# Decoder layer with routed experts: the expert down product from high parts and rests, with the down weights split on the chip for each tile

## The edit

The down product now uses split parts as well. For tile i, ScalarE copies the tile's down weights to the high part (`down_high`, 128 x 1024, fp32r), two tiles ahead, and VectorE subtracts to get the rest (`down_rest`), one tile ahead. The transposed hidden rows are copied by ScalarE to their high part, and VectorE makes their rest. TensorE multiplies four chunks of 128 by three products each, twelve in all with 256 columns: high rows by high and rest weights first, then, after one more wait, rest rows by high weights. The buffers of the silu and of the hidden product become single, and several buffers move.

```diff
@@ -132,8 +132,20 @@
         work = [(0, sb("work0", [P, 1024]))]
         with nc.sbuf_tensor("work1", [P, 3072], F32) as work1:
             work.append((1024, work1))
+
+        down_high, down_rest = [], []
+        with ExitStack() as for_experts:
+            def sb_here(name, shape, dt=F32R):
+                return for_experts.enter_context(nc.sbuf_tensor(name, shape, dt))
+
+            ex_act, ex_hid = sb_here("ex_act", [P, I], F32), sb_here("ex_hid", [P, I], F32)
+            down_high.append(sb_here("down_high0", [P, IC * D]))
+            hidT_high, hidT_rest = sb_here("hidT_high", [P, IC, P]), sb_here("hidT_rest", [P, IC, P])
         sh_high = sb("sh_high", [P, 2, DC * I], F32R)
         feat_high = sb("feat_high", [P, DC, S], F32R)
+        with ExitStack() as for_experts:
+            down_high.append(sb_here("down_high1", [P, IC * D]))
+            down_rest += [sb_here(f"down_rest{par}", [P, IC * D]) for par in range(2)]
         work.append((4096, sb("work2", [P, 4096])))
 
         def view(at, *shape):
@@ -175,9 +187,7 @@
         free, free_rank = sb("free", [P, 2, E]), sb("free_rank", [P, 2, E])
         pad_token, number16 = sb("pad_token", [P, E]), sb("number16", [P, 2], BF16)
         pad_part, index = sb("pad_part", [P, RING]), sb("index", [P, RING], I32)
-        ex_act, ex_hid = view(1024, 2, I), view(2048, 2, I)
-        ex_hidT = view(3072, IC, P)
-        ex_y = view(6656, 2, D)
+        ex_y = sh_act[1].rearrange("p (a d) -> p a d", a=2)
 
         st0, mv0, rs0 = sb("st0", [P, QT, 6]), sb("mv0", [P, QT, 2]), sb("rs0", [P, QT])
         st1, mv1, rs1 = sb("st1", [P, QT, 6]), sb("mv1", [P, QT, 2]), sb("rs1", [P, QT])
...
@@ -597,9 +609,21 @@
             rows_copy(0, 0)
             rows_copy(1, 1)
             act.wait_ge(s_raw[E - 1], 32)
-            def silu(i, par):
+            def silu(i, par, begun=True):
                 act.wait_ge(s_eg, i + 1)
-                nc.scalar.activation(ex_act[:, par, :], bank[1 + par][:, :], ACT.Silu).then_inc(s_eact, 1)
+                if begun:
+                    act.wait_ge(s_ehid, i)
+                nc.scalar.activation(ex_act[:, :], bank[1 + par][:, :], ACT.Silu).then_inc(s_eact, 1)
+
+            def hiddenT_high(i):
+                act.wait_ge(s_ehT, i + 1)
+                nc.scalar.activation(hidT_high[:, :, :], bank[5][:, :].rearrange("p (a b) -> p a b", a=IC),
+                                     ACT.Copy).then_inc(s_ehTc, 1)
+
+            def down_high_of(i, par):
+
+                e = act.value_load(tile_exp[0:1, bass.ds(i, 1)], min_val=0, max_val=E - 1)
+                nc.scalar.activation(down_high[par][:, :], ew_down[:, e, :], ACT.Copy).then_inc(s_dh, 1)
 
             def weigh(i, r, begun):
                 par = r % 2
@@ -609,22 +633,36 @@
                 nc.scalar.activation(ex_y[:, par, :], bank[6 + par][:, 0:D], ACT.Copy,
                                      scale=slot_row[r][:, D + 1:D + 2]).then_inc(s_ey, 1)
 
-            silu(0, 0)
-
-            def step(j, r, last, begun=True):
+            act.wait_ge(s_texp, 1)
+            act.wait_ge(s_dn, 16 * (E - 1))
+            down_high_of(0, 0)
+            silu(0, 0, False)
+
+            def step(j, r, last, begun=True, first=False):
                 i = RING * j + r
                 par = r % 2
                 if last >= 1:
                     silu(i + 1, 1 - par)
+                hiddenT_high(i)
                 if last >= 2:
                     rows_copy(i + 2, par)
+                if first:
+                    down_high_of(1, 1)
                 weigh(i, r, begun)
+                if last >= 2:
+                    down_high_of(i + 2, par)
 
             for r in range(RING):
-                step(0, r, 2, r >= 2)
+                step(0, r, 2, r >= 2, r == 0)
                 if r < IC:
                     last_weights_high(r)
-            with act.Fori(1, SLOT_TILES // RING) as j:
+
+            without_last = (LAST_FROM - 2) // RING
+            with act.Fori(1, without_last) as j:
+                for r in range(RING):
+                    step(j, r, 2)
+            act.wait_ge(s_dn_last, 16)
+            with act.Fori(without_last, SLOT_TILES // RING) as j:
                 for r in range(RING):
                     step(j, r, 2)
             for i in range(SLOT_TILES // RING * RING, SLOT_TILES):
@@ -987,16 +1025,25 @@
             def hidden(i, par):
                 dve.wait_ge(s_eact, i + 1)
                 dve.wait_ge(s_eu, i + 1)
-                tt(ex_hid[:, par, :], ex_act[:, par, :], bank[3 + par][:, :], ALU.mult).then_inc(s_ehid, 1)
-
-            def hiddenT(i):
-                dve.wait_ge(s_ehT, i + 1)
-                nc.vector.tensor_copy(ex_hidT, bank[5][:, :].rearrange("p (a b) -> p a b", a=IC)).then_inc(s_ehTc, 1)
+                tt(ex_hid[:, :], ex_act[:, :], bank[3 + par][:, :], ALU.mult).then_inc(s_ehid, 1)
+
+            def hiddenT_rest(i):
+                dve.wait_ge(s_ehTc, i + 1)
+                tt(hidT_rest[:, :, :], bank[5][:, :].rearrange("p (a b) -> p a b", a=IC), hidT_high[:, :, :],
+                   ALU.subtract).then_inc(s_ehTr, 1)
+
+            def expert_of(i):
+                return dve.value_load(tile_exp[0:1, bass.ds(i, 1)], min_val=0, max_val=E - 1)
+
+            def down_rest_of(i, par):
+                e = expert_of(i)
+                dve.wait_ge(s_dh, i + 1)
+                tt(down_rest[par][:, :], ew_down[:, e, :], down_high[par][:, :], ALU.subtract).then_inc(s_dr, 1)
 
             def index_of(i, r):
 
 
-                e = dve.value_load(tile_exp[0:1, bass.ds(i, 1)], min_val=0, max_val=E - 1)
+                e = expert_of(i)
                 number = slot_row[r][:, D:D + 1]
                 nc.vector.scalar_tensor_tensor(out=pad_part[:, r:r + 1], in0=number, scalar=0.0,
                                                in1=pad_token[:, bass.ds(e, 1)], op0=ALU.is_lt,
@@ -1007,7 +1054,9 @@
 
             def step(j, r, last):
                 i, par = RING * j + r, r % 2
-                hiddenT(i)
+                if last >= 1:
+                    down_rest_of(i + 1, 1 - par)
+                hiddenT_rest(i)
                 if last >= 2:
                     rows_rest(i + 2, par)
                 if last >= 1:
@@ -1016,6 +1065,7 @@
 
             dve.wait_ge(s_texp, 1)
             dve.wait_ge(s_pad, 1)
+            down_rest_of(0, 0)
             hidden(0, 0)
             for r in range(RING):
                 step(0, r, 2)
@@ -1308,14 +1358,24 @@
             def hidden_turn(i, par):
                 pe.wait_ge(s_ehid, i + 1)
                 for c in range(IC):
-                    ins = nc.tensor.transpose(bank[5][:, c * P:(c + 1) * P], ex_hid[:, par, c * P:(c + 1) * P], ident[:, :])
+                    ins = nc.tensor.transpose(bank[5][:, c * P:(c + 1) * P], ex_hid[:, c * P:(c + 1) * P], ident[:, :])
                 ins.then_inc(s_ehT, 1)
 
-            def down(i, par, e):
+            def down(i, par):
+                def chunk_of(w, c):
+                    return w[:, c * D:(c + 1) * D]
+
+                y = bank[6 + par][:, 0:D]
                 pe.wait_ge(s_ehTc, i + 1)
+                pe.wait_ge(s_dr, i + 1)
                 pe.wait_ge(s_ey, i + 1)
-                sum_over(bank[6 + par][:, 0:D], [(ex_hidT[:, c, :], ew_down[:, e, c * D:(c + 1) * D])
-                                                 for c in range(IC)]).then_inc(s_ed, 1)
+                for c in range(IC):
+                    for n, w in enumerate((down_high[par], down_rest[par])):
+                        mm(y, hidT_high[:, c, :], chunk_of(w, c), start=(c == n == 0), stop=False)
+                pe.wait_ge(s_ehTr, i + 1)
+                for c in range(IC):
+                    ins = mm(y, hidT_rest[:, c, :], chunk_of(down_high[par], c), start=False, stop=(c == IC - 1))
+                ins.then_inc(s_ed, 1)
 
             shared(0, False, range(3, IC))
             for t in range(1, B):
@@ -1330,31 +1390,27 @@
 
             pe.wait_ge(s_x3, NT)
 
-            def step(j, r, last, first=False):
+            def step(j, r, last):
                 i = RING * j + r
                 par = r % 2
                 if last >= 1:
                     e_next = expert_of(i + 1)
                     gate(i + 1, 1 - par, e_next)
-                e = expert_of(i)
                 if last >= 2:
                     rows_turn(j + (r + 2) // RING, (r + 2) % RING)
                 hidden_turn(i, par)
                 if last >= 1:
                     up(1 - par, e_next)
-                if first:
-                    pe.wait_ge(s_dn, 16 * (E - 1))
-                down(i, par, e)
+                down(i, par)
 
 
             without_last = (LAST_FROM - 1) // RING
             for r in range(RING):
-                step(0, r, 2, r == 0)
+                step(0, r, 2)
             with pe.Fori(1, without_last) as j:
                 for r in range(RING):
                     step(j, r, 2)
             pe.wait_ge(s_wr, E - 1 + IC)
```

(7 more changed lines are left out.)

## The computation

```python
def _L0_ffn_ref(x, ...):                    # x: (4, 512, 256); 8 experts, 2 for each token, inner size 512
    ...
    g = jax.nn.silu(jnp.einsum('th,ehi->tei', xf, gate_w))
    u = jnp.einsum('th,ehi->tei', xf, up_w)
    combined = jnp.einsum('tei,eih,te->th', g * u, down_w, w)     # w: routing weight, zero for all but two experts
    return shared + combined.reshape(b, s, h)

x = x + _L0_attn_ref(_layernorm(x, axis=-1), ...)
x = x + _L0_xattn_ref(_layernorm(x, axis=-1), ctx_1024, ctx_1024, mask_BxSxS2_bk1, ...)
x = x + _L0_ffn_ref(_layernorm(x, axis=-1), ...)
```

## Where the time went without the edit

| Quantity | Value |
|---|---|
| Time, median of 3 runs | 452.35 us |
| The profiled execution's own time | 452.24 us |
| Its span | 450.4 us |
| TensorE products busy in the span | 424.1 us (94%) |
| VectorE busy | 240.5 us (53%) |
| ScalarE busy | 153.1 us (34%) |
| GpSimd busy | 131.7 us (29%) |
| 300 to 330 us: TensorE, VectorE, ScalarE busy | 30.00, 12.17, 7.59 us |
| 300 to 330 us: granted TensorE clock | 1.00 |
| Down products (float32) in the cost groups | 312 instructions, 73.8 us |

### One profiled run, no edit

How to read it: one execution, slowest core, us unless ns; L and a number is a source line. 1 busy time by engine, 2 the same in 40 slices (tenths; PEclk the granted TensorE clock), 3 DMA queues, 4 the chain that set the end, 5 groups by cost and what they waited for, 6 DMA issues and landing times.

```text
span 450.4 us, 6769 instructions
## 1 busy us (share of the span) xinstructions
PE 424.1 (94%) x2000; PEld 335.7 (75%) x2001; DVE 240.5 (53%) x642; ACT 153.1 (34%) x289; POOL 131.7 (29%) x126
## 2 busy tenths in 40 slices
PE   3999999899999989999999999999999999999991
PEld 3776655467777778777878888888888888888871
DVE  4388765488777758448573544333444333444340
ACT  3112333655555551515242422222222222222220
POOL 3032432011010101788710432223332223322232
PEclk9999999999999999999999999999999999999997
DMA  8999430000000082624565333333233323233222
GB/s 237 384 304 275 193 105 1 17 15 17 13 18 6 1 298 85 183 91 165 184 190 189 48 47 55 54 47 59 49 47 55 50 47 58 47 49 56 35 25 23
DMA packets 37271, 43.04 MB, mean 96 GB/s; under 512 B 3328, under 2 KB 30592, under 8 KB 37248
## 3 DMA queue, kind: packets, MB, share of 16 engines
q1 hardware_dynamic: 29952, 33.39, 24.3%
q0 software_dynamic: 7152, 9.34, 12.8%
q10 hardware_dynamic: 144, 0.00, 0.0%
HBM read 26.14 MB, written 16.59 MB: 95 GB/s over the span
## 4 chain that ended last, share of the span: by engine, by line
PE 59%; issue 19%; POOL 9%; DVE 6%; DMA 2%; ACT 2%; POOLq 1%; SPq 0%; DVEq 0%
PE bank L1036 51%; POOL slot_in L440 8%; PE bank L1311 4%; PE bank L1290 2%; PE bank L1218 2%; PE bank L1043 1%; DVE work L658 1%; POOL rs L405 1%; DMA x<-in_x 1%; DMA slot_in<-rows_all,slot 1%; DVE st L645 1%; ACT L567 1%; DMA work<-slot_in 0%; DVE work L845 0%; POOLq L44 0%
## 5 line engine op out<-in xcount | busy, mean ns | idle before, releaser
L450 POOL DMA_INDIRECT out<-work,index x39 | 61.9, 1586 | 155.6 <-ACT work L609 153.3
L1036 PE MATMUL bank<-ew_down,work 128*128 x312 | 73.8, 379 | 0.9 <-DVE work L994 0.9
L994 DVE COPY work<-bank 128x512 f32<-128x512 f32 x39 | 27.0, 691 | 85.5 <-PE bank L1311 85.5
L1036 PE MATMUL bank<-ew_high,row_high 128*128 x156 | 71.7, 460 | 0.0
L1036 PEld LDWEIGHTS bank<-ew_down,work 128*128 128x128 f32 x312 | 59.0, 189 | 10.6 <-issue 1.1
L1036 PE MATMUL bank<-ew_high,row_rest 128*128 x156 | 61.9, 397 | 0.0
L1036 PE MATMUL bank<-ew_rest,row_high 128*128 x156 | 61.5, 394 | 0.0
L609 ACT ACTIVATE work<-bank,work 128x256 f32<-128x256 f32 x39 | 18.5, 474 | 115.8 <-PE bank L1036 106.8
L405 POOL TENSOR_TENSOR rs<-mv,minus_half 128x1 f32<-128x1 f32 (+1 forms) x24 | 17.5, 729 | 111.2 <-DVE mv L653 111.2
L440 POOL DMA_INDIRECT slot_in<-rows_all,slot x32 | 39.3, 1227 | 26.1 <-DVE rows_all L912 16.7
L990 DVE TENSOR_TENSOR work<-work,bank 128x512 f32<-128x512 f32 x39 | 26.8, 687 | 19.3 <-PE bank L1036 19.3
(11 more groups left out here) (163 smaller groups left out, 659.2 us busy)
## 6 DMA issues: line engine op xcount, KB each, us to landing
slot_in<-pad_row SPq DMA_DIRECT2D x1, 5031.0 KB, 27.9
work<-slot_in SPq DMA_DIRECT2D x39, 129.0 KB, 2.1
ew_gu<-in_gate_w SPq DMA_DIRECT2D x8, 512.0 KB, 9.1
ew_gu<-in_up_w SPq DMA_DIRECT2D x8, 512.0 KB, 10.3
ew_down<-in_down_w SPq DMA_DIRECT2D x8, 512.0 KB, 5.0
x<-in_x SPq DMA_DIRECT2D x4, 512.0 KB, 8.3
out<-x SPq DMA_DIRECT2D x4, 512.0 KB, 3.3
ctx_late<-in_ctxT SPq DMA_DIRECT2D x3, 512.0 KB, 8.8
```

Source lines behind the costliest of these rows:

```text
L450: nc.gpsimd.indirect_dma_start(out=sums, out_offset=bass.IndirectOffsetOnAxis(ap=index[:, r:r + 1], axis=0), in_=ex_y[:, r % 2, :], in_off ...
L994: nc.vector.tensor_copy(ex_hidT, bank[5][:, :].rearrange("p (a b) -> p a b", a=IC)).then_inc(s_ehTc, 1)
L1036: ins = mm(dst, lhsT, rhs, start=(n == 0), stop=(n == len(pairs) - 1))
```

## Measured

The kernel needs nearly the same time, 0.34% more.

The changed kernel takes 453.37 us (median of 8 executions, 452.13 to 454.56) against 451.96 us before (median of 8, 451.51 to 453.02). The ratio is 1.0034, with a 95% interval of 1.0021 to 1.0047: slower by 0.34%, about 1.5 us. Forecast were 446.5 us.

A forecast was written before the change was run, and what follows sets the result against it. The prediction took TensorE to bound the routed-expert stage: 452.35 - 8.5 (steady tiles) + 4.2 (first tiles) gave near 448 us, or 442 us with cheaper weight loads; it took 446.5 us, between 441 and 453.

The forecast's parts named there:

- Twelve products take 1.5 us, and 0.25 to 0.43 us a tile are saved.: TensorE's down product: twelve 256-column products at 0.125 us replace 1.75 us of float32, saving 0.25 us; at 0.11 us each, 0.43.
- The feared 0.19 us for each weight load: Strongest way to slower: unhidden weight loads make the twelve products take 2.3 us, time near 475 us; slower had chance 0.15.
- Both engines have room, so the 34 steady tiles gain 8.5 us.: Steady tiles: ScalarE's high copy ready at 3.1 us, VectorE's rest at 3.9, needed at 3.4 and about 4.4; gain 8.5 us.
- Tile 0 loses 1.9 us.: First tile: VectorE waits for the second expert split, made after ScalarE's hidden copy; down product ends about 1.9 us later.
- The next four tiles take 5.75 us, another 2.3 us.: Tiles 1 to 4: the last expert's gate and up pieces share the chain; about 5.75 us a tile, another 2.3 us lost.
- The figure taken: Whole kernel: 446.5 us, taken between the sum near 448 us and 442 us with weight loads nearer their floor.

## Looking back

### Why the prediction was wrong

The forecast was 446.5 us, faster by 1.3%; measured were 453.37 us, slower by 0.34% and above the forecast's range of 441 to 453 us.

The main cause is the place of the weight split, not the products. With the split left out from tile 2 on and all twelve products kept, the kernel took 446.09 us, a ratio of 0.9876 to before against 1.0034 with it. So the split costs 7.1 us, though both engines that make it are far from full. TensorE pays for it in two places. In the first five tiles both parts of the split stand in the chain that bounds them, ahead of work that TensorE waits for. In the later tiles VectorE makes the weights' rest first, and the hidden rows' rest comes too late for what TensorE's sequencer still has to do behind the wait for it.

- **"Twelve products take 1.5 us, and 0.25 to 0.43 us a tile are saved."** Right. They start 0.12 us apart, and a tile in which TensorE never stands idle takes 4.87 us instead of 5.17 us. The page "TensorE: Matmul & The Clock Gate" of the Trainium skill (section Back-to-back issue gap) gives N/2.4 + 2.5 ns for a single product's gap, which is an estimated 109 ns at 256 columns; the trace has 0.12 us. The feared 0.19 us for each weight load did not come.
- **"Both engines have room, so the 34 steady tiles gain 8.5 us."** This is the step that failed. The engines' times were forecast roughly right: the hidden rows' rest was to be ready 3.9 us after a tile's first gate load, and it is ready after 3.7 to 4.0 us in the tiles without a gap and after 4.17 us in one with a gap (310.79 to 314.96 us). The need was set wrong, at 4.4 us, when the product that reads it can start. Behind the wait for it TensorE's sequencer has the next expert's number still to read, and from the wait's end to the next gate product it needs 1.0 us. So the rest is needed 1.0 us ahead of the next gate product, at 3.9 us of a tile of 4.87 us, and at 4.17 us it was 0.3 us late for that: eight such tiles took about 5.16 us each. The loop's return comes between the wait and that read, which makes it 1.4 us in four tiles (up to 5.55 us each; 5.1 us where the split is left out). Tiles 5 to 37 gained 4.7 us instead of 8.5 us. With the number read ahead of the down product and nothing else changed, the kernel took 450.19 us, 3.2 us less by the medians, and the gaps were gone from every tile that did so.
- **"Tile 0 loses 1.9 us."** Mis-sized: it lost 3.4 us. The wait of 1.75 us for the second split was foreseen, and moving that split early took back 1.77 us of the trace and 1.5 us of the median (451.89 us). Overlooked was what the first high part waits for: the down weights, which in the change's trace land 2.3 us after the stage begins, and behind that wait ScalarE's own read of the expert's number, so that the copy starts another 0.97 us later. Before, TensorE needed them first in its down product, by when they had landed; now ScalarE needs them ahead of the first silu, and that costs the remaining 1.6 us.
- **"The next four tiles take 5.75 us, another 2.3 us."** Right in its mechanism: they take 5.65 us and lose 1.9 us, by the chain that was named.
- **The figure taken.** The sum gave 448 us, and 446.5 us was chosen in the hope of cheaper weight loads. That moved the forecast the wrong way by 1.5 us.

With both orders altered (the weights' rest last on VectorE, the number read ahead on TensorE) the change takes 447.47 us, a ratio of 0.9886 to before: the products' gain is real, and the two orders were what ate it.

The profiled execution of the change accounts for a loss of about 0.7 us, once the stretch ahead of the stage is left out, and it was the fastest of its eight; the median is 1.2 us above it. Three of the five variants' traces show TensorE at the lower clock in tile 0, the change's own does not. Whether its other executions had that is open.

### What to carry to other kernels

A wait in the middle of an engine's stream has two deadlines: its data must be there when the instruction could start, and early enough for all that the sequencer has to do behind it (reads of numbers, address work, branches) before the queue runs dry. Shorter products bring the second one nearer: the same read was hidden behind eight float32 products of 0.22 us, and is not behind four of 0.12 us. So put reads of loop-dependent numbers ahead of such waits (a loop's return behind the wait costs still more), let the engine that feeds the wait do its other, less urgent work afterwards, and write down for a new per-tile step what its first instance waits for, since the fill has no slack.

### What the runs showed of the hardware

- Reading one number from a table on the chip into TensorE's sequencer and asserting its range takes about 0.6 us, 0.30 us of them the read; the next product that uses it starts 0.26 us later. Where the loop's return stands ahead of the read, 1.36 to 1.43 us pass from the end of the wait to that product instead of 1.0 us. In the kernel with only VectorE's order altered the same read took 0.49 us in the median, up to 0.64 us. In 21 of its 24 reads over 0.4 us VectorE's sequencer read the same table at the same time, and in 27 of 28 such reads of the kernel before; but so it did in 19 of the change's 37 reads, which all took 0.30 us. The cause stays open.
- In the two kernels with the weights' rest last on VectorE, GpSimd's part of the scatter took 1.9 us in the median (up to 2.6 us) instead of 1.55 us. In the first of them 38 of the 39 begin while VectorE makes the rest of the weights, and each ends 1.42 to 1.48 us after that pass does (one began at 387.30 us, the pass ended at 388.12 us, and it took 2.24 us). In the change such a pass begins 0.6 us or more after the scatter, which then takes 1.55 us. With both orders altered TensorE lost nothing by it.
- After 2.17, 2.19 and 2.50 us of idle time ahead of tile 0's transposes the granted clock fell to 0.50 (three variants); after 1.38, 1.69 and 1.73 us it stayed at 1.00 (the change and two variants). In the first three the last down weights had landed 2.8 to 3.1 us after the stage began, in the others 1.8 to 2.4 us after. The page "TensorE: Matmul & The Clock Gate" of the Trainium skill (section Back-to-back issue gap) gives N/1.2 ns for a cold single product, an estimated 213 ns at 256 columns, and the trace has 0.21 us there. So how late the down weights land decides about 1.5 us of lower clock besides the idle time itself, which may be why the executions of the two kernels with VectorE's order altered spread over 3 to 4 us where those of before spread over 1.5 us; only the one trace, with both orders altered, was worked out, so this is not shown.
